# GpSimd scales and adds the first image's result; ScalarE asks for t from the third chunk on

## The edit

GpSimd does for the first image, in two passes, what VectorE and ScalarE did: Z = Z * FA + FB in place (a tensor_scalar, which waits for nothing but the factors), then Z = Z + x1 (a tensor_tensor), with the scaling of the next tile issued ahead of each add. Stores of the first image wait for that sum. ScalarE issues the DMAs of t for chunks 2 to 15; GpSimd keeps those of chunks 0 and 1. VectorE waits for the 64 sums before it begins with the second image's. Two semaphores of constant tables become one.

```diff
@@ SyncE @@
             def store_out(i):
                 n, k = i // KIN % CHUNKS, i % KIN
-                sp.wait_ge(o_done, i + 1)
+                if i < ZT:
+                    sp.wait_ge(sum_done, i + 1)
+                else:
+                    sp.wait_ge(o_done, i - ZT + 1)
@@ GpSimd @@
-            for zc in range(ALLC):
+            for zc in range(2):
                 pool.wait_ge(t_out, 16 * KCP * (zc + 1))
                 at_least(pool, yl_done, KCP * zc)
                 pool.dma_start(TB[:], d["t"][zc]).then_inc(t_in, 16)
+
+            def scale_first(i):
+                k = i % KIN
+                nc.gpsimd.tensor_scalar(Z[i][:], Z[i][:], FA[0][:, k:k + 1], FB[0][:, k:k + 1], ALU.mult, ALU.add).then_inc(scaled, 1)
+
+            def add_first(i):
+                pool.wait_ge(scaled, i + 1)
+                pool.wait_ge(xs_in[i % len(XS)], 16 * (i // len(XS) + 1))
+                nc.gpsimd.tensor_tensor(Z[i][:], Z[i][:], XS[i % len(XS)][:], ALU.add).then_inc(sum_done, 1)
+
+            pool.wait_ge(fin_ready, 1)
+            scale_first(0)
+            for i in range(ZT):
+                if i + 1 < ZT:
+                    scale_first(i + 1)
+                add_first(i)
@@ ScalarE @@
+            def load_t(zc):
+                act.wait_ge(t_out, 16 * KCP * (zc + 1))
+                act.wait_ge(yl_done, KCP * zc)
+                act.dma_start(TB[:], d["t"][zc]).then_inc(tn_in, 16)
...
                 if i < INBANK:
                     z_evict(i)
+                if zc + 2 < ALLC and k == KIN - 2:
+                    load_t(zc + 2)
                 if zc + 1 < ALLC and 2 <= k < 2 + KCP:
                     y_scale(zc + 1, k - 2)
                 if i == ZT + 3:
                     first_std()
-
-                for j in range(adds_by(i - ZT - 2), adds_by(i - ZT - 1)):
-                    fin(j)
@@ VectorE @@
                 if i == ZT:
                     first_mean()
-                for j in range(adds_by(i - ZT - 1), adds_by(i - ZT)):
-                    add_x1(j)
                 stats(i)
...
             second_mean()
             fin_scale(1)
+            v.wait_ge(sum_done, ZT)
             for i in range(ZT, IMGS * ZT):
                 add_x1(i)
```

More of the change, by code:

```diff
@@ L156 @@
 ENDS = F_ENDS + P_ENDS
-def adds_by(x):
-    return max(0, min(64, max(x - 3, (4 * x - 19) // 3)))
 O1_ROWS = ROWS + 2
@@ L354, in program @@
     w1_in, w2_in = sems("w1_in", 4), sems("w2_in", len(VGROUPS))
-    wo_in, bn_in, tabc_in, cst_in = (sem(n) for n in ("wo_in", "bn_in", "tabc_in", "cst_in"))
+    wo_in, bn_in, tables_in = (sem(n) for n in ("wo_in", "bn_in", "tables_in"))
     eps_set, std_done, bn_chain = sem("eps_set"), sem("std_done"), sem("bn_chain")
@@ L360, in program @@
     x_in, xh_done, xl_done, x_used = sems("x_in", XR), sem("xh_done"), sem("xl_done"), sem("x_used")
+    tn_in, scaled = sem("tn_in"), sem("scaled")
     x0_in, x0h_done, x0l_done = sem("x0_in"), sem("x0h_done"), sem("x0l_done")
@@ L526, in _ @@
             for dst, src in ((BASE, "base"), (BOFF, "boff"), (BASEI, "basei")):
-                sp.dma_start(dst[:], d[src]).then_inc(tabc_in, 16)
+                sp.dma_start(dst[:], d[src]).then_inc(tables_in, 16)
             for dst, src in ((IDENT, "ident"), (ONES, "ones"), (GN, "gn")):
-                sp.dma_start(dst[:], d[src]).then_inc(cst_in, 16)
+                sp.dma_start(dst[:], d[src]).then_inc(tables_in, 16)
             def table(i):
@@ L943, in y_scale @@
                 img = zc // CHUNKS
-                act.wait_ge(t_in, 16 * (zc + 1))
+                if zc < 2:
+                    act.wait_ge(t_in, 16 * (zc + 1))
+                else:
+                    act.wait_ge(tn_in, 16 * (zc - 1))
                 act.wait_ge(coef_done, img + 1)
@@ L1021, in second_std @@
                 nc.scalar.activation(FIN[1][:, 4:5], PM[:, 5:6], ACT.Sqrt, scale=1.0 / (128 * CHUNKS), bias=FIN[1][:, 3:4]).then_inc(fstd_done, 1)
+            def load_t(zc):
+                act.wait_ge(t_out, 16 * KCP * (zc + 1))
+                act.wait_ge(yl_done, KCP * zc)
+                act.dma_start(TB[:], d["t"][zc]).then_inc(tn_in, 16)
             def fin(i):
                 act.wait_ge(sum_done, i + 1)
-                nc.scalar.activation(out_tile(i), out_tile(i), ACT.Identity, bias=FB[i // ZT][:, i % KIN:i % KIN + 1]).then_inc(o_done, 1)
+                nc.scalar.activation(out_tile(i), out_tile(i), ACT.Identity, bias=FB[1][:, i % KIN:i % KIN + 1]).then_inc(o_done, 1)
             for i in range(IMGS * ZT):
@@ L1175, in table_places @@
                 if i == 0:
-                    v.wait_ge(tabc_in, 48)
+                    v.wait_ge(tables_in, 96)
                 v.wait_ge(off_done, 4 * i + 4)
@@ L1497, in add_x1 @@
                 j, k = i // 2, i % KIN
[L1498 to L1503, removed]
+                v.wait_ge(*x1_landed(j))
+                x1 = XT[x1_slot(j)][:, i % 2, :]
                 z = Z[i % ZRING] if i < INBANK else ZB[i % 6]
-                nc.vector.scalar_tensor_tensor(out=out_tile(i), in0=z[:], scalar=FA[i // ZT][:, k:k + 1], in1=x1,
+                nc.vector.scalar_tensor_tensor(out=out_tile(i), in0=z[:], scalar=FA[1][:, k:k + 1], in1=x1,
                                                op0=ALU.mult, op1=ALU.add).then_inc(sum_done, 1)
-            v.wait_ge(cst_in, 48)
+            v.wait_ge(tables_in, 96)
             for i in range(IMGS * ZT):
@@ L1592, in select @@
                 if s == 0:
-                    pe.wait_ge(cst_in, 48)
+                    pe.wait_ge(tables_in, 96)
                 pe.wait_ge(ys_done, s + 1)
```

## The program it belongs to

```python
t = einsum('oc,bchw->bohw', Wt, x1)      # 1024 -> 512 channels
p = einsum('oc,bchw->bohw', Wp, x1)
g = einsum('oc,bchw->bohw', Wg, x1)
att = einsum('bkn,bn->bk', p_taylor, g)  # three sums for each image
y = einsum('bk,bkn->bn', att, t_taylor)  # a polynomial of t of degree two
z = einsum('oc,bchw->bohw', Wz, y)       # 512 -> 1024 channels
mu, var = mean and variance of z over each whole image
out = (z - mu) * rsqrt(var + EPS) * gn_w + gn_b + x1
```

## Where the time went without the edit

| what | value |
|---|---|
| median of three runs | 2346.39 us |
| the profiled execution's own time | 2357.98 us |
| its span in the profile | 2356.2 us |
| TensorE busy | 2237.8 us, 95% |
| VectorE busy | 1587.4 us, 67% |
| ScalarE busy | 1245.7 us, 53% |
| GpSimd busy | 768.9 us, 33% |
| 1960 to 2100 us: DMA share | 0.14 to 0.17 |
| 2170 to 2250 us: DMA share | 0.86 to 0.87 |
| the last 56 us: DMA share | 0.98, at 382 GB/s |

### Profiler output for the unedited kernel

The page is one execution under the profiler, slowest core; times in us unless marked ns, Lnnn a source line. Parts: engine busy times, 40 slices in busy tenths (PEclk is TensorE's granted clock), DMA queues, the critical chain, the costliest instruction groups (busy, mean ns, idle before and its releaser), DMA issues.

```text
span 2356.2 us, 29724 instructions
## 1 busy us (share of the span) xinstructions
PE 2237.8 (95%) x10190; PEld 1853.5 (79%) x10190; DVE 1587.4 (67%) x3216; ACT 1245.7 (53%) x2427; POOL 768.9 (33%) x706
## 2 busy tenths in 40 slices
PE   8999999999989999999999999999999999999970
PEld 6888888888868888888888787778778888888860
DVE  4222326776878898889888887788786225457765
ACT  6444444444455666565565565556554224447755
POOL 0100012343234565546656665565462000000000
PEclk9999999999989999999999999999999999999995
DMA  9998989999998998889888888888785121116889
GB/s 312 321 321 277 315 294 393 401 402 397 393 362 294 318 344 307 305 310 327 300 305 307 306 283 297 297 302 297 255 295 196 50 81 36 54 54 225 315 310 381
DMA packets 289720, 668.02 MB, mean 284 GB/s; under 512 B 27008, under 2 KB 101504, under 8 KB 283424
## 3 DMA queue, kind: packets, MB, share of 16 engines
q0 software_dynamic: 88048, 322.81, 39.4%
q1 hardware_dynamic: 172432, 262.64, 31.2%
q10 hardware_dynamic: 29088, 80.67, 9.2%
HBM read 435.52 MB, written 230.49 MB: 283 GB/s over the span
## 4 chain that ended last, share of the span: by engine, by line
PE 85%; DVE 5%; ACT 3%; issue 2%; DMA 2%; SPq 1%; POOL 0%; DVEq 0%; ACTq 0%
PE bank L196 23%; PE bank L198 23%; PE bank L197 23%; PE bank L1568 5%; PE bank L1569 5%; PE bank L1570 5%; DVE a L1080 3%; ACT z L1025 2%; PE bank L1587 2%; DMA g<-vwide,tbl 1%; DMA xin<-in_x 1%; PE bank L1613 0%; DVE a L1064 0%; DVE a L1061 0%; SPq L494 0%
## 5 line engine op out<-in xcount | busy, mean ns | idle before, releaser
L681 POOL DMA_INDIRECT g<-vwide,tbl x512 | 586.7, 1146 | 580.6 <-DVE a L1064 244.3
L196 PE MATMUL bank<-x1h,wlh 128*128 128x512 f32 x1536 | 606.9, 395 | 9.4 <-issue 5.2
L197 PE MATMUL bank<-x1l,wlh 128*128 128x512 f32 x1536 | 604.0, 393 | 4.5 <-issue 4.2
L198 PE MATMUL bank<-x1h,wll 128*128 128x512 f32 x1536 | 603.8, 393 | 3.9 <-issue 3.8
L1080 DVE SCALAR_TENSOR_TENSOR a<-g,tbl,a 128x256 f32<-128x256 f32 x1224 | 528.3, 478 | 19.9 <-DMA g<-vwide,tbl 14.7
L708 ACT ACTIVATE g<-g,tbl 128x256 f32<-128x256 f32 x1008 | 425.4, 498 | 177.9 <-DMA g<-vwide,tbl 143.0
L196 PEld LDWEIGHTS bank<-x1h,wlh 128*128 128x128 f32 x1536 | 291.6, 190 | 74.6 <-issue 15.4
L197 PEld LDWEIGHTS bank<-x1l,wlh 128*128 128x128 f32 x1536 | 291.8, 190 | 68.4 <-issue 8.8
L198 PEld LDWEIGHTS bank<-x1h,wll 128*128 128x128 f32 x1536 | 291.6, 190 | 66.8 <-issue 5.6
L792 ACT ACTIVATE vb<-bank 128x512 f32<-128x512 f32 (+1 forms) x320 | 174.0, 554 | 187.2 <-PE bank L1570 145.7
L1568 PE MATMUL bank<-w2h,o1h 128*128 128x512 f32 (+1 forms) x640 | 236.7, 370 | 0.0
(11 more groups left out here) (180 smaller groups left out, 3213.7 us busy)
## 6 DMA issues: line engine op xcount, KB each, us to landing
vwide<-vb SPq DMA_DIRECT2D x256, 256.0 KB, 4.3
vwide<-vb SPq DMA_DIRECT2D x112, 512.0 KB, 4.1
xf<-in_x SPq DMA_DIRECT2D x32, 1024.0 KB
x<-xf ACTq DMA_DIRECT2D x32, 1024.0 KB
out<-z SPq DMA_DIRECT2D x122, 256.0 KB, 5.1
xin<-in_x ACTq DMA_DIRECT2D x54, 512.0 KB
t<-ts ACTq DMA_DIRECT2D x64, 256.0 KB
tb<-t POOLq DMA_DIRECT2D x16, 1024.0 KB, 5.5
```

The costliest lines, as they stand in the source:

```text
L196: nc.tensor.matmul(out, wh, xh, start=first, stop=False)
L197: nc.tensor.matmul(out, wh, xl, start=False, stop=False)
L198: return nc.tensor.matmul(out, wl, xh, start=False, stop=last)
L681: pool.indirect_dma_start(slot[:].rearrange("p a c -> p (a c)"), None, d["vwide"][img], bass.IndirectOffsetOnAxis(ap=at[:, i, tap(u), 0:1] ...
```

## Expected

DMA engines bound the end, so time follows the first image's end: some 16 us later at 2.4 us a tile, about 5 us back, 11 to 14 us slower. Predicted 2359 us, between 2337 and 2390.

## Measured

Change in run time: +0.43%.

The change makes the kernel slower: 2352.14 us against 2341.8 us (medians of 26 runs each), a ratio of 1.0043 with a 95% interval of 1.0024 to 1.0061.

What follows compares the result with a forecast made beforehand.

Steps and rivals of the forecast that it cites:

- What bounds the end: Kernel's end: full DMA engines bound it, not an engine; the time follows the end of the first image.
- The prediction's sum for the end: After the second image's x1 loads start: 33.6 MB (x1 in, result out) at 408 GB/s, 82 us, to 2356.
- The price of a tile: First image: GpSimd's two passes take between 1.4 and 2.8 us a tile, likeliest 2.4 us.
- What comes back: After the first image, some 16 us late: about 5 us regained, as DMA engines were half idle from 2262 to 2272.
- the old path: First image before the change: VectorE and ScalarE finish 64 tiles between 2124.39 and about 2262, 2.16 us a tile.
- the break-even: First image: the change costs nothing if GpSimd's two passes together take 2.16 us a tile.
- ScalarE's requests of t and freed engine time: Freed time on VectorE and ScalarE gains nothing; t asked for by ScalarE changes little.
- The limit on the other side: If GpSimd needs 2.0 us a tile or less, first image ends by 2252, time about 2338 us; faster 0.22.

## Looking back

### Why the prediction was right

The forecast was 2359 us, 11 to 14 us more than the kernel before, whose median had been 2346.39 us in three runs. Measured were 10.3 us more (2352.14 against 2341.8 us, ratio 1.0043, interval 1.0024 to 1.0061). Of the 6.9 us between forecast and measurement 4.6 are the median before, which is lower over 26 runs; 2.3 are the loss itself, forecast too large.

**The main cause.** GpSimd finishes a first-image tile in 2.41 us, VectorE and ScalarE together did it in 2.21 us, and so the first image ends some 13 us later against TensorE's last product. Only then may the second image's x1 be loaded, and all that is left, x1 in and results out, runs through DMA engines that are full (407 GB/s) to the end. With the pace of VectorE and ScalarE slowed by program and GpSimd doing no arithmetic, the kernel took 2352.64 us against 2341.51 (ratio 1.004), and the part after TensorE's last product was 80.8 us long, as with the change (80.95), where it was 70.35 before.

**What bounds the end.** The prediction took the DMA engines as the bound, and the end of the first image as what the time follows. That held: over six kernels profiled (the two compared, and four that change one thing each), the tail after the last z product shrank from 80.95 to 65.6 us in the order in which the first x1 load came earlier (7.2 to 43.9 us ahead of that product's end). TensorE's end did not move: from the end of the first image's statistics to its last product it took 172.6 us, before 173.4. The prediction's sum for the end, 82 us at 408 GB/s, is what the bytes need at the full rate; from the first x1 load to the end of the span it was 91.0 us before, as the engines were not full in the first of them, and 88.2 us after.

**The price of a tile.** It put GpSimd's two passes at 2.4 us, between 1.4 us (VectorE's speed) and 2.8 us (half of it). The traces show 2.41 us. That it agrees to 0.01 us is luck in part: no row gave a price for either pass, and the prediction named VectorE's two-input passes beside them as a reason for a high value but did not size what they cost. The 2.41 us are made of two parts. Undisturbed, the scaling takes 0.78 us and the add 1.29 us, a pair every 2.01 us as the timeline shows. The rest is contention with VectorE's passes that have two operands in SBUF: GpSimd's 128 passes took 156.2 us, where 64 x (0.776 + 1.294) would be 132.5. With those VectorE passes of the second image reading their second operand from PSUM, all 128 stayed at 0.76 to 1.33 us, and the last stage (from the end of the first image's statistics to the end of the kernel) took 240.5 us, against 253.6 with the change and 243.8 before. (The whole kernel took 2331.55 us, 0.4% less than before, interval 0.1% to 0.7%; more than half of that lies ahead of the last stage and is not explained.) So in the last stage the contention is what turns a small gain into a loss. How it looks, GpSimd and VectorE interleaved in the kernel after:

```profile
2128.63 0.77 POOL L697 TENSOR_SCALAR z<-z,fa,fb 128x512 f32<-128x512 f32 x1
...
2128.97 2.23 DVE L1402 TENSOR_TENSOR tb<-ub,tb 128x512 f32<-128x512 f32 x1
...
2129.36 1.29 POOL L702 TENSOR_TENSOR z<-z,xs 128x512 f32<-128x512 f32 x1
2130.63 1.22 POOL L697 TENSOR_SCALAR z<-z,fa,fb 128x512 f32<-128x512 f32 x1
```

VectorE's square takes 0.69 us alone and 2.23 here: it starts while GpSimd scales, waits through the add too, and ends at 2131.2, while GpSimd's next scaling takes 0.45 us more than its 0.77. The Trainium skill (SBUF — State Buffer, SBUF: two separate sides) says that the two engines share a pair of ports as an exclusive lock, which a VectorE instruction with two SBUF inputs takes. The trace agrees with it, and the run with the operand in PSUM bears out its condition. The Trainium skill (GPSIMD Engine Reference, Performance versus the Vector engine) has a two-input add take GpSimd 1.96 times VectorE's time, on 2048 elements; here, on 512, it is 1.29 to 0.69 us, 1.9 times.

**What comes back.** The prediction had the first image 16 us late and 5 us of it back from DMA engines that had been half idle for ten microseconds. Measured: 13.5 us late at the first x1 load, 2.9 us back, 10.6 us left. Both terms were too large, the first because it let the old path run from 2124.39 to 2262 us, when it ran from VectorE's first add at 2123.61 to ScalarE's last pass at 2264.74, so that the break-even is 2.21 us a tile and not 2.16.

**ScalarE's requests of t and freed engine time.** It called both worthless. With the requests moved alone the ratio was 0.9995 (0.9978 to 1.0012). The freed time was not tried by itself; between 2080 and 2290 us the trace before shows TensorE waiting for 0.7 us only until its last product, and for no other engine, and its z stage with the change is only 0.8 us shorter.

**The limit on the other side.** The prediction let a GpSimd that needs 2.0 us a tile or less gain 8 us, and called more impossible because the later x1 buffers come free only with the last z products. The reason held, the 8 us were too much. With the scaling pass left out, GpSimd needed 1.9 us a tile with its waits, the load came 23 us earlier than before, and the kernel was as fast as before (ratio 1.0002, interval 0.998 to 1.0025), its last stage 3.9 us shorter in the profile. The step that failed is the filling of the gained time: with its free slots full the DMA engines stood at a share of 0.36 for 13 us and 0.52 for the last 8, as SyncE waited 16.5 us for the last y and 16.7 us for the last z products to free the next slots. Part of the miss is the run's own: VectorE's passes for y were stretched so far that TensorE waited 2.5 us for y, and its z stage was 0.9 us longer than before.

**What stays open.** How the waits between GpSimd and VectorE are dealt out (a VectorE pass waited through one GpSimd pass at some places and through two at others) was not tried. The timed runs of the kernel with the operand in PSUM spread widely (2319.03 to 2351.26 us) and are faster by more than its last stage shows: 3.3 us in one profile, against 10 us between the medians. So what the operand in PSUM is worth over the kernel before is not settled; that it takes away the change's loss is, as its last stage is 13.1 us shorter than with the change.

### What to carry to other kernels

When the end of a kernel is DMA-bound, ask which event lets the last transfers start, and price a move of work by what it does to that event: here 0.2 us more on each of 64 tiles made a loss, though it took 47 us of adds off VectorE and 46 us of bias passes (64 of 0.72 us) off ScalarE, for which TensorE had not waited. Before moving elementwise work to GpSimd, count what VectorE does beside it with two SBUF operands: passes of 0.78 and 1.29 us became 1.03 and 1.41, and VectorE's own 0.69 and 0.75 became 0.95 and 0.96. And freeing buffers earlier pays only as far as there are buffers to free: a 23 us earlier start shortened the part after TensorE's last product by 4.7 us, and the timed runs show no gain clear of noise.

### What the runs showed of the hardware

GpSimd's scaling pass (two operations, one tensor operand, 128x512 fp32) is slowed by VectorE more than its add is: 1.03 us on average against 0.78 undisturbed (the longest 1.72), the add 1.41 against 1.29 (the longest 1.74). With the add alone, back to back, VectorE came off worse than with the two passes: its low part of y, four in a row, took 1.21 us on average against 0.96 with the change and 0.75 without GpSimd. Moving VectorE's second operand to PSUM removed every long pass on both engines, at the same speed for VectorE (0.68 and 0.74 us for 504 columns). VectorE's statistics pass, with one operand of 128x512 in SBUF, was not stretched beside GpSimd: 0.70 us at most in 54 passes.
